# A fused FFN - attention - FFN block on one Trainium2 core: attention's opening in another order

## The chip, the cores and the metric

The kernel runs on one core of a Trainium2 chip. The time is device microseconds (us) of one execution, and lower is better. Engines are named as the profile names them: PE is TensorE (matmuls; PEld its weight loads), DVE is VectorE, ACT is ScalarE, POOL is GpSimd, and SP is SyncE, which here only issues DMAs.

## What is computed

A layer in three parts over 16 sequences of 512 tokens, 256 features each: half of a routed FFN is added, then attention, then half of the same FFN again. Attention has 16 heads of 16 features; each head's score is the sum of its own dot product and of one rotary dot product (32 features) that all heads share.

```python
x = x + 0.5 * ffn(layernorm(x))
x = x + attn(layernorm(x))
x = x + 0.5 * ffn(layernorm(x))

# attn, on its normalised input x
c_kv = x @ W_kv_down                                   # 256 -> 128
k_rope = rotary(c_kv @ W_k_rope)                       # 32 features
k = (c_kv @ W_k_up).reshape(B, T, 16, 16)
v = (c_kv @ W_v_up).reshape(B, T, 16, 16)
q = (x @ W_q).reshape(B, T, 16, 16)
q_rope = rotary(x @ W_q_rope)
scores = einsum('bqhd,bkhd->bhqk', q, k) + einsum('bqr,bkr->bqk', q_rope, k_rope)[:, None]
w = softmax(where(causal, -inf, scores / sqrt(48)))
return einsum('bhqk,bkhd->bqhd', w, v).reshape(B, T, 256) @ W_o
```

## The kernel before

The three parts run one after the other, with a barrier between them. Only `attention_phase` is touched. All order in it is written out by hand: each engine has its own instruction stream, and streams meet in semaphores.

**What is done for a sequence b.** Layer norm: DVE takes statistics (L976, L982), POOL the reciprocal root (`ln`, L905 and L907), DVE applies it (L990) into `xn`. Then ten units of projection, each of which fills one of two PSUM banks (unit number modulo 2): U_XT (0 and 1, transposes of `xn`), U_CKV (2), U_QKR (3, both rotary projections at once), U_Q0 (4), U_K (5 and 6), U_Q1 (7), U_V (8 and 9). PE writes the bank (`project`), ACT copies it out (`copy_out`, L1191). Queries and keys are kept as a high and a low float16 part: ACT writes the high part, DVE subtracts it from the bank (`second_part`, L1023) and with that frees the bank. For the rotary unit DVE makes `rot` in three steps (`rotate`, L1001, L1003, L1010), ACT rounds it (`first_rotary_part`, L1201), POOL makes its low parts (L912, L920).

**Through memory.** The heads have to be laid out again. SP writes q, k_hi and k_lo of the whole sequence to scratch memory (`write_k`, L825; `write_q`, L831), waits for the landing of what it wrote, and reads them back for one group g of four heads at a time into `qs`, `ks_hi` and `ks_lo` (`load_stack`, L844). There are four groups. POOL issues DMAs that copy the rotary rows beside them, for each group too (`load_rope`, L939).

**Maxima and scores.** For each group PE multiplies queries and keys once to find row maxima (`maximum`, L1311) into three banks in turn, and DVE reduces them (L1042). That is 12 units for a group, and one more, the transpose of the previous group's maxima (L1301, L1034), which SP carries to the last row of `qs` (`load_max`, L850 and L852). Then PE makes the scores (L1325, L1327), ACT the exponentials (L1210), POOL masks them (L930), PE weighs v (L1341).

**The order.** Before the loop over sequences (`body`) there is an opening. It does all projections of sequence 0, then those of sequence 1 up to U_K[1], then the maxima of groups 0 and 1 of sequence 0. In the loop, body b makes the scores of sequence b, the maxima two groups ahead, and the projections of sequence b + 2. In the opening PE's stream is:

```python
for u in range(N_U):
    if u == U_QKR:
        pe.wait_ge(set_up, 6)
    project(0, u)
for u in range(U_Q1):
    project(1, u)
for g in range(2):
    stacked(0, g)          # waits for the loads of group g
    for p in range(N_MX):
        if g or p != 2:
            maximum(0, g, p)
```

POOL's stream in the opening, which stays as it is, is `ln(0)`, `part_rotary_q(0)`, `part_rotary_k(0)`, `load_rope(0, 0)`, `ln(1)`, `load_rope(0, 1)`, `load_rope(0, 2)`, and the rotary parts of sequence 1. ACT copies out in the order of unit numbers, in both kernels.

Of the kernel before, what the change touches and what calls it, by code (L numbers as in the profile page):

```python
# [14 lines left out]
P = 128  # L15
# [637 lines left out]
def attention_phase(nc, psum, const, x_in, x_out, w, scratch):  # L653
# [11 lines left out]
    with ctx:  # L665
# [96 lines left out]
        N_LO = 2  # L762
        N_STACK = 2
# [16 lines left out]
        def mx(G, p):  # L780

            if G == 0:
                return p if p < 2 else p - 1
            if G == NG * NB:
                return N_MX * G - 1
            return N_MX * G - 1 + p

# [20 lines left out]
        with nc.Block() as block:  # L808
            @block.sync
            def _(sp):  # L810
# [22 lines left out]

                def load_stack(b, g, first):
                    if g == 0:
                        sp.wait_ge(hi_written, 16 * N_HI * (b + 1))
# [3 lines left out]
                    for dst, key, loaded in ((qs, "q", stack_loaded), (ks_hi, "k_hi", stack_loaded), (ks_lo, "k_lo", score_loaded)):  # L840
                        if key == "k_lo" and g == 0:
                            sp.wait_ge(lo_written, 16 * N_LO * (b + 1))
# [41 lines left out]
                write_k(0)  # L884
                write_q(0)
                for g in range(3):
                    load_stack(0, g, True)
# [84 lines left out]
            def _(dve):  # L972
# [39 lines left out]
                def second_part(b, u):  # L1012
# [4 lines left out]
                    if b and u in (U_Q0, U_K[0]):  # L1017
                        dve.wait_ge(*((hi_written, 16 * N_HI * b), (lo_written, 16 * N_LO * b))[n])
# [119 lines left out]
                second_part(0, U_Q0)  # L1138
                for u in U_K:
                    second_part(0, u)  # L1140
                second_part(0, U_Q1)
                for half in range(2):
                    ln_statistics(1, half)
                ln_combine(1)
                for half in range(2):
                    ln_apply(1, half)
                for part in range(3):
                    rotate(1, part)
                second_part(1, U_Q0)
                second_part(1, U_K[0])  # L1150
                for g in range(2):
                    for p in range(N_MX):
                        if g or p != 2:
                            maximum(0, g, p)
                for b in range(NB):
                    body(b)
# [8 lines left out]
            def _(act):  # L1165
                act.preload_act_table(ACT.Exp)

                def copy_out(b, u):
# [11 lines left out]
                    elif u in (*U_Q, *U_K):  # L1180
                        if u == U_Q0 and b:
                            act.wait_ge(hi_written, 16 * N_HI * b)
# [70 lines left out]
            def _(pe):  # L1253
# [138 lines left out]
                for u in range(N_U):  # L1392
                    if u == U_QKR:
                        pe.wait_ge(set_up, 6)
                    project(0, u)
                for u in range(U_Q1):
                    project(1, u)
                for g in range(2):
                    stacked(0, g)
                    for p in range(N_MX):  # L1400
                        if g or p != 2:
                            maximum(0, g, p)
                pe.wait_ge(row_of_ones, 16)
# [67 lines left out]
```

## Time and profile before

| | before |
|---|---|
| median of 3 runs | 1398.36 us (1397.85 to 1409.02) |
| the profiled execution | 1402.91 us, its span 1400.9 us |
| mean granted TensorE clock | 0.941 of full |
| PE busy | 1214.0 us, 87% of the span |
| DVE busy | 1051.3 us, 75% |
| ACT busy | 763.1 us, 54% |
| POOL busy | 700.1 us, 50% |
| attention, first x load to last store of its result | 247.8 to about 1154 us |

The profile is of one execution. The span is divided by the phases: the first FFN ends at about 247 us, attention runs to about 1154 us, the second FFN takes the rest. Busy time of PE includes matmuls that run at a halved clock, so its share says little of how much work there is. In the rows below, "PEclk" is the granted TensorE clock as a share of full speed (0.50 is 1.2 GHz, 1.00 is 2.4 GHz), and "[idle before <-releaser]" is how long the engine stood still ahead of the instruction and what ended the wait.

### The profile page before, as it was taken

To read this page: it belongs to the slowest core of one execution; us is meant where nothing else is said; L and a number is where in the kernel's file an instruction comes from. 1 tells how busy PE (TensorE), PEld (TensorE's weight loads), DVE (VectorE), ACT (ScalarE), POOL (GpSimd) and SP (SyncE) were. 2 spreads that over 40 slices of the span, in tenths; PEclk is the share of its full clock that TensorE was granted. 3 is DMA by queue.
4 is the path that set the end of the run, shared out by engine and by line. 5 is a ranking of instruction groups with operands and counts; after the bars stand their busy time and mean duration, and the time that the engine had idled before them with its cause. 6 is when DMAs were issued, how large, how long until landed. Compare 5 with 4: busy or idle time off the path is not lost. (4 is left out here: it accounts for less than half of the span.)

```text
span 1400.9 us, 27871 instructions
## 1 busy us (share of the span) xinstructions
PE 1214.0 (87%) x7802; PEld 748.5 (53%) x7802; DVE 1051.3 (75%) x4316; ACT 763.1 (54%) x1698; POOL 700.1 (50%) x1119
## 2 busy tenths in 40 slices
PE   5783995589999999999999999999999976773995
PEld 4663764235555555555555555555555435663773
DVE  6874885368878878878878878887887727874895
ACT  5772663225555555555555555555565536772663
POOL 3774676224444444543553553543544313774776
PEclk9996998669999999999999999999999987996998
DMA  9424563265565555555556556555545318224663
GB/s 315 155 86 148 164 196 108 75 153 151 140 151 160 144 146 161 148 141 166 148 137 170 145 136 169 146 136 159 156 122 156 80 40 266 81 85 141 179 192 96
DMA packets 150664, 204.92 MB, mean 146 GB/s; under 512 B 19738, under 2 KB 125617, under 8 KB 150385
## 3 DMA queue, kind: packets, MB, share of 16 engines
q1 hardware_dynamic: 119312, 116.31, 27.5%
q0 software_dynamic: 28320, 84.18, 23.8%
q10 hardware_dynamic: 2880, 2.66, 0.7%
q8 instruction: 65, 1.06, 0.3%
q14 instruction: 87, 0.70, 0.2%
HBM read 82.70 MB, written 71.86 MB: 110 GB/s over the span
## 5 line engine op out<-in xcount | busy, mean ns | idle before, releaser
L1210 ACT ACTIVATE at_probs<-bank 128x512 f32<-128x512 f32 (+1 forms) x768 | 389.6, 526 | 351.3 <-PE bank L1327 350.8
L1042 DVE CUSTOM_DVE_ANT_0 at_masked<-bank,at_causal 128x128 bf16<-128x128 f32 (+3 forms) x1024 | 460.9, 482 | 102.6 <-PE bank L1311 99.0
L930 POOL TENSOR_SCALAR_AFFINE_SELECT at_probs<-at_probs 128x256 f32<-128x256 f32 x512 | 202.4, 420 | 438.1 <-ACT at_probs L1210 436.7
L1325 PE MATMUL bank<-at_qs,at_ks_hi 97*128 97x512 f16 (+3 forms) x1024 | 310.0, 303 | 5.4 <-ACT at_probs L1210 2.5
L1327 PE MATMUL bank<-at_qs,at_ks_lo 96*128 96x512 f16 (+3 forms) x1024 | 281.8, 301 | 0.0
L1311 PE MATMUL bank<-at_ks_hi,at_qs 96*128 96x128 f16 (+3 forms) x1024 | 267.7, 304 | 5.5 <-DVE at_nmax L1042 3.6
L605 PE MATMUL bank<-ffn_we,f_sxT 128*128 x568 | 157.4, 402 | 11.5 <-issue 8.9
L1325 PEld LDWEIGHTS bank<-at_qs,at_ks_hi 97*128 97x128 f16 x1024 | 99.2, 97 | 114.2 <-issue 47.9
L252 POOL DMA_INDIRECT routed<-f_rows,f_row_i x128 | 124.4, 972 | 67.9 <-DVE f_row_i L435 35.7
L1341 PE MATMUL bank<-at_probs,at_v 128*32 128x512 f32 (+3 forms) x2048 | 152.6, 439 | 2.4 <-POOL at_probs L930 1.4
L1327 PEld LDWEIGHTS bank<-at_qs,at_ks_lo 96*128 96x128 f16 x1024 | 101.0, 99 | 93.9 <-issue 47.8
L1311 PEld LDWEIGHTS bank<-at_ks_hi,at_qs 96*128 96x128 f16 x1024 | 99.7, 98 | 83.3 <-DVE at_nmax L1042 16.1
L562 PE MATMUL bank<-ffn_wg,f_xT 128*128 128x256 f32 x512 | 125.7, 403 | 0.0
L605 PEld LDWEIGHTS bank<-ffn_we,f_sxT 128*128 128x128 f32 x568 | 98.8, 194 | 35.3 <-issue 25.6
L1341 PEld LDWEIGHTS bank<-at_probs,at_v 128*32 128x32 f32 x2048 | 63.6, 110 | 94.0 <-issue 83.3
L562 PEld LDWEIGHTS bank<-ffn_wg,f_xT 128*128 128x128 f32 x512 | 102.4, 205 | 14.3
L340 ACT ACTIVATE f_act_out<-f_pre,f_srow 128x256 f32<-128x256 f32 x142 | 72.1, 508 | 49.8 <-DVE f_pre L515 48.4
L1052 DVE STREAM_TRANSPOSE at_o_T<-bank 128x512 f32<-128x512 f32 x64 | 45.3, 708 | 71.0 <-PE bank L1341 69.3
L550 PE MATMUL bank<-ident,f_xn 128*128 128x128 f32 x256 | 40.1, 307 | 64.2 <-ACT f_xn L296 61.8
L279 POOL DMA_INDIRECT x<-f_y,f_to_i x71 | 72.9, 1027 | 39.9 <-DVE f_y L524 22.6
L279 POOL DMA_INDIRECT out<-f_y,f_to_i x71 | 72.5, 1021 | 39.5 <-DVE f_y L524 24.4
L597 PE MATMUL bank<-ident,f_sxn 128*128 128x128 f32 x284 | 56.9, 285 | 38.1 <-DVE f_sxn L508 38.0
(128 smaller groups left out, 1908.8 us busy)
## 6 DMA issues: line engine op xcount, KB each, us to landing
f_srow<-routed SPq DMA_DIRECT2D x130, 130.0 KB, 2.4
at_qs<-at_rot_q POOLq DMA_DIRECT2D x64, 256.0 KB, 3.2
at_ks_hi<-at_rot_k_hi POOLq DMA_DIRECT2D x64, 256.0 KB, 4.5
at_ks_lo<-at_rot_k_lo POOLq DMA_DIRECT2D x64, 256.0 KB, 5.3
f_rows<-in_x SPq DMA_DIRECT2D x16, 512.0 KB, 8.9
at_x<-x SPq DMA_DIRECT2D x16, 512.0 KB, 4.8
scratch_k_hi<-at_k_hi SPq DMA_DIRECT2D x32, 256.0 KB, 3.3
scratch_k_lo<-at_k_lo SPq DMA_DIRECT2D x32, 256.0 KB, 3.4
```

The lines of the kernel that those rows point to most:

```text
L252: nc.gpsimd.indirect_dma_start(out=routed, out_offset=bass.IndirectOffsetOnAxis(ap=row_i[:, n, t:t + 1], axis=0), in_=rows[:, n, t, :], in ...
L279: nc.gpsimd.indirect_dma_start(out=x_out, out_offset=bass.IndirectOffsetOnAxis(ap=to_i[:, j % SHORT:j % SHORT + 1], axis=0), in_=y[:, j % ...
L340: nc.scalar.activation(act_out[:, j % SHORT, :], pre[:, j % SHORT, :], ACT.Relu, scale=srow[:, j % RING, D + 2:D + 3]).then_inc(act_ready, 1)
L562: last = nc.tensor.matmul(out, xT[:, n % 2, c, t * P:(t + 1) * P], wg[:, c, :], start=c == 0, stop=c == DC - 1)
L605: last = nc.tensor.matmul(product_ps[j % SHORT][:, 0:D], sxT[:, j % SHORT, c, :], we[:, c, bass.ds(column, D)], start=c == 0, stop=c == DC ...
L930: nc.gpsimd.affine_select(out=tiles, in_=tiles, compare_op=ALU.is_ge, fill=0.0, base=0, pattern=[[0, 2], [1, P]], channel_multiplier=-1).t ...
L1042: last = nc.vector.tensor_tensor_reduce(masked[:, (p - (p > 2)) % 2, at:at + n], bank[:, at:at + n], causal[:, T - n:T], 1.0, MASKED, ALU. ...
L1210: nc.scalar.activation(probs[:, g % 2, hq, at:at + n], SC[(s + j) % 2][:, 0:n], ACT.Exp, scale=SCALE).then_inc(probs_ready, 1)
L1311: last = nc.tensor.matmul(out[:, at:at + n], qs[0:KC, slot, i * P:(i + 1) * P], ks_hi[0:KC, slot, 0:n], start=True, stop=True)
L1325: nc.tensor.matmul(bank[:, at:at + n], ks_hi[:, slot, keys], qs[:, slot, kt * P:T], start=True, stop=False)
L1327: last = nc.tensor.matmul(bank[:, at:at + n], ks_lo[:, slot, keys], qs[0:KC, slot, kt * P:T], start=False, stop=True)
L1341: last = nc.tensor.matmul(O[32 * hq:32 * hq + 32, kt * P:T], v[:, b % 2, kt, GH * g + hq, :], probs[:, g % 2, hq, K_OFF[kt]:K_OFF[kt] + K_ ...
```

## The change

Four parts, all in the opening of `attention_phase`. No instruction of the loop over sequences changes; two waits in it compare against another number, since the queries' and keys' high parts of sequence 0 now take four writes and not three.

1. PE projects the rotary unit ahead of U_CKV, for sequence 0 and for sequence 1.
2. SP writes q and k of sequence 0 in two halves of 128 features (`write_half`); the loads of group 0 need only the first half and are issued ahead of the second.
3. DVE does the layer norm of sequence 1 amid the work for sequence 0: its statistics behind `rotate(0)`, its application behind U_K[0]'s second part, ahead of those of U_K[1] and U_Q1.
4. Of sequence 1's projections only U_XT and U_QKR stand ahead of the maxima; U_CKV, U_Q0 and U_K stand among the maxima on PE, and the rotation and the second parts among them on DVE.

```diff
+                def write_half(c):
+
+                    for u in (U_Q[c], U_K[c]):
+                        wait_out(sp, 0, u)
+                    sp.dma_start(scratch["q"][0].rearrange("(c p) s n -> p c s n", p=P)[:, c], q2[:, c]).then_inc(hi_written, 16)
+                    for key, part, written in (("k_hi", k_hi, hi_written), ("k_lo", k_lo, lo_written)):
+                        sp.dma_start(scratch[key][0].rearrange("(c p) s n -> p c s n", p=P)[:, c],
+                                     part[:, c].unsqueeze(1).broadcast_to([P, 2, T])).then_inc(written, 16)
+
                 def load_stack(b, g, first):
-                    if g == 0:
-                        sp.wait_ge(hi_written, 16 * N_HI * (b + 1))
+                    if b == 0 and g == 0:
+                        sp.wait_ge(hi_written, 16 * 2)
+                    elif g == (2 if b == 0 else 0):
+                        sp.wait_ge(hi_written, hi_all(b))
...
-                write_k(0)
-                write_q(0)
-                for g in range(3):
+                write_half(0)
+                load_stack(0, 0, True)
+                write_half(1)
+                for g in range(1, 3):
                     load_stack(0, g, True)
...
-                second_part(0, U_Q0)
-                for u in U_K:
-                    second_part(0, u)
-                second_part(0, U_Q1)
                 for half in range(2):
                     ln_statistics(1, half)
                 ln_combine(1)
+                second_part(0, U_Q0)
+                second_part(0, U_K[0])
                 for half in range(2):
                     ln_apply(1, half)
-                for part in range(3):
-                    rotate(1, part)
-                second_part(1, U_Q0)
-                second_part(1, U_K[0])
+                second_part(0, U_K[1])
+                second_part(0, U_Q1)
                 for g in range(2):
                     for p in range(N_MX):
                         if g or p != 2:
                             maximum(0, g, p)
+                        if g == 0 and p in (0, 1, 3):
+                            rotate(1, (0, 1, 3).index(p))
+                        if (g, p) == (0, 9):
+                            second_part(1, U_Q0)
+                        if (g, p) == (0, 12):
+                            second_part(1, U_K[0])
...
-                for u in range(N_U):
-                    if u == U_QKR:
-                        pe.wait_ge(set_up, 6)
+                for u in U_XT:
                     project(0, u)
-                for u in range(U_Q1):
+                for u in U_XT:
+                    wait_out(pe, 0, u)
+                pe.wait_ge(set_up, 6)
+                project(0, U_QKR)
+                project(0, U_CKV)
+                for u in range(U_Q0, N_U):
+                    project(0, u)
+                for u in U_XT:
                     project(1, u)
+                for u in U_XT:
+                    wait_out(pe, 1, u)
+                project(1, U_QKR)
                 for g in range(2):
                     stacked(0, g)
                     for p in range(N_MX):
                         if g or p != 2:
                             maximum(0, g, p)
+                        if (g, p) in ((0, 3), (0, 6), (0, 9), (1, 0)):
+                            project(1, {(0, 3): U_CKV, (0, 6): U_Q0, (0, 9): U_K[0], (1, 0): U_K[1]}[g, p])
```

DVE, from the rotation of sequence 0 (`at_turned`) to the first maximum (`at_masked`), before:

```order
L1010 TENSOR_TENSOR at_rot<-at_turned 64x512
L1023 TENSOR_TENSOR at_q<-bank,at_q 128x512
L1023 TENSOR_TENSOR at_k_lo<-bank,at_k_hi 128x512 x2
L1023 TENSOR_TENSOR at_q<-bank,at_q 128x512
L976 BN_STATS at_stats<-at_x 128x6 x4
L982 BN_AGGR at_mv<-at_stats 128x2 x4
L990 TENSOR_SCALAR at_xn<-at_x,at_mv,at_rstd 128x256 x4
L1001 TENSOR_TENSOR at_turned<-bank,at_rope 64x512
```

and after:

```order
L1030 TENSOR_TENSOR at_rot<-at_turned 64x512
L996 BN_STATS at_stats<-at_x 128x6 x4
L1002 BN_AGGR at_mv<-at_stats 128x2 x4
L1043 TENSOR_TENSOR at_q<-bank,at_q 128x512
L1043 TENSOR_TENSOR at_k_lo<-bank,at_k_hi 128x512
L1010 TENSOR_SCALAR at_xn<-at_x,at_mv,at_rstd 128x256 x4
L1043 TENSOR_TENSOR at_k_lo<-bank,at_k_hi 128x512
L1043 TENSOR_TENSOR at_q<-bank,at_q 128x512
```

The layer norm of sequence 1 has moved up past the second parts: the statistics past all four, the application past two of them. In the rows of after the line numbers are those of the changed file, some 20 higher.

PE, from the projections of sequence 1 to the first maxima (`at_ks_hi,at_qs`), before:

```order
L1266 MATMUL bank<-ident,at_xn 128x128 x8
L1274 MATMUL bank<-at_xT,at_w_down 128x512 x2
L1274 MATMUL bank<-at_xT,at_w_qkr 128x512 x2
L1274 MATMUL bank<-at_xT,at_w_q 128x512 x2
L1281 MATMUL bank<-at_ckvT,at_w_ku 128x512 x2
L1311 MATMUL bank<-at_ks_hi,at_qs 128x128
```

and after (the maxima between the projections are three units, of 128 and 256, of 384 and of 512 columns):

```order
L1288 MATMUL bank<-ident,at_xn 128x128 x8
L1296 MATMUL bank<-at_xT,at_w_qkr 128x512 x2
L1333 MATMUL bank<-at_ks_hi,at_qs 128x128
L1333 MATMUL bank<-at_ks_hi,at_qs 128x256
L1333 MATMUL bank<-at_ks_hi,at_qs 128x384
L1333 MATMUL bank<-at_ks_hi,at_qs 128x512
L1296 MATMUL bank<-at_xT,at_w_down 128x512 x2
...
L1296 MATMUL bank<-at_xT,at_w_q 128x512 x2
...
L1303 MATMUL bank<-at_ckvT,at_w_ku 128x512
```

Of the five projections of sequence 1 behind its transposes, only the rotary one still stands ahead of the first maximum.

SP, from the first half's writes over the loads of group 0 to the first write of the second half, after:

```order
L844 DMA scratch_q<-at_q 128x1024
L846 DMA scratch_k_hi<-at_k_hi 256x1x512
L846 DMA scratch_k_lo<-at_k_lo 256x1x512
L863 DMA at_qs<-scratch_q 32x4x512
L863 DMA at_ks_hi<-scratch_k_hi 32x4x512
L863 DMA at_ks_lo<-scratch_k_lo 32x4x512
L844 DMA scratch_q<-at_q 128x1024
```

Before, all five writes (two of k_hi, two of k_lo, one of q with twice the rows) stood ahead of the first load. The bytes written and read are the same.

## Rows read from the trace of the kernel before

**Rows 1.** Windows: start:end and length in us, busy us (instructions), PEclk, DMA share, GB/s.

```profile
core 0: us, PE busy (x) PEld busy (x) DVE busy (x) ACT busy (x) POOL busy (x), PEclk, DMA share, GB/s
257.20:277.60 20.40, 16.71 (x33) 7.78 (x33) 4.79 (x8) 5.94 (x11) 5.46 (x6) 0.69 0.26 63
277.60:296.00 18.40, 11.76 (x28) 5.29 (x29) 6.36 (x17) 5.10 (x9) 8.46 (x11) 0.85 0.98 236
296.00:310.10 14.10, 13.13 (x38) 3.55 (x37) 13.48 (x65) 0.64 (x2) 1.87 (x3) 0.50 0.46 113
...
395.70:448.40 52.70, 52.32 (x376) 28.84 (x374) 42.84 (x166) 29.34 (x61) 24.73 (x49) 1.00 0.57 151
```

**Rows 2.** Timeline, sequence 0: start us, us, engine line op out<-in xcount [idle <-releaser].

```profile
257.16 0.38 SPq L818 DMA_DIRECT2D at_x<-x  x1
...
259.94 3.58 PE L1274 MATMUL bank<-at_xT,at_w_down 128*128 128x512 f32 x4 [0.78 <-ACT at_xT L1191]
263.35 1.88 PE L1274 MATMUL bank<-at_xT,at_w_qkr 128*128 128x512 f32 x4
265.37 0.68 DVE L1001 TENSOR_TENSOR at_turned<-bank,at_rope 64x512 f32<-64x512 f32 x1 [8.23 <-PE bank L1274]
...
267.51 0.63 ACT L1201 ACTIVATE at_rot_q<-at_rot 32x512 f16<-32x512 f32 x1 [3.36 <-DVE at_rot L1010]
...
268.21 1.14 POOL L912 TENSOR_TENSOR at_rot_q<-at_rot,at_rot_q 32x512 f16<-32x512 f32 x1 [12.49 <-ACT at_rot_q L1201]
270.56 0.68 DVE L1023 TENSOR_TENSOR at_k_lo<-bank,at_k_hi 128x512 f16<-128x512 f32 x1
...
273.86 0.62 POOL L939 DMA_DIRECT2D at_ks_lo<-at_rot_k_lo  x1
...
276.85 0.69 DVE L1023 TENSOR_TENSOR at_q<-bank,at_q 128x512 f16<-128x512 f32 x1 [2.72 <-ACT at_q L1191]
```

**Rows 3.** Timeline, sequence 1, from its statistics to the first maximum.

```profile
277.46 1.39 DVE L976 BATCH_NORM_STATS2 at_stats<-at_x 128x6 f32<-128x256 f32 x4
277.48 0.60 ACT L1191 ACTIVATE at_v<-bank 128x512 f32<-128x512 f32 x1 [0.66 <-PE bank L1285]
...
279.36 0.23 POOL L905 TENSOR_SCALAR at_veps<-at_mv 128x4 f32<-128x4 f32 x1 [4.88 <-DVE at_mv L982]
...
280.76 1.38 DVE L990 TENSOR_SCALAR at_xn<-at_x,at_mv,at_rstd 128x256 f32<-128x256 f32 x4 [1.49 <-POOL at_rstd L907]
...
283.73 1.90 SPq L844 DMA_DIRECT2D at_ks_hi<-scratch_k_hi  x1
...
294.16 2.07 PE L1281 MATMUL bank<-at_ckvT,at_w_ku 128*128 128x512 f32 x2 [2.25 <-DVE at_q L1023]
296.02 1.27 PE L1311 MATMUL bank<-at_ks_hi,at_qs 96*128 96x128 f16 x4
```

**Rows 4.** Timeline at the end of the opening: the maxima's transpose, its DMA, the first score.

```profile
304.20 0.27 DVE L1034 TENSOR_SCALAR at_nmaxT<-bank 16x128 f16<-16x128 f32 x1
...
308.96 0.63 PE L1325 MATMUL bank<-at_qs,at_ks_hi 97*128 97x512 f16 x1
```

**Rows 5.** DMA issues by line, KB each, us to landing; each fence line from its own short stretch.

```profile
at_x<-x SPq DMA_DIRECT2D x1, 512.0 KB, 3.9
...
scratch_k_hi<-at_k_hi SPq DMA_DIRECT2D x2, 256.0 KB, 5.7
...
scratch_q<-at_q SPq DMA_DIRECT2D x1, 512.0 KB, 4.6
...
at_ks_hi<-scratch_k_hi SPq DMA_DIRECT2D x1, 128.0 KB, 9.0
...
at_ks_hi<-scratch_k_hi SPq DMA_DIRECT2D x1, 128.0 KB, 4.7
```

**Rows 6.** Windows of the loop's first 10 us, columns as in rows 1.

```profile
308.70:314.00 5.30, 5.30 (x19) 2.89 (x19) 4.37 (x19) 2.50 (x5) 0.78 (x2) 0.50 0.46 112
314.00:319.00 5.00, 5.00 (x27) 2.81 (x26) 3.06 (x14) 2.52 (x6) 0.76 (x2) 0.96 0.61 211
```

More of the change, by code:

```diff
@@ L762, in attention_phase @@
         N_LO = 2
+        N_HI_MORE = 1
         N_STACK = 2
@@ L786, in mx, with hi_all @@
             return N_MX * G - 1 + p
+        def hi_all(b):
+            return 16 * (N_HI * (b + 1) + N_HI_MORE)
         def unit(p):
@@ L840, in load_stack @@
                     for dst, key, loaded in ((qs, "q", stack_loaded), (ks_hi, "k_hi", stack_loaded), (ks_lo, "k_lo", score_loaded)):
-                        if key == "k_lo" and g == 0:
+                        if key == "k_lo" and b == 0 and g == 0:
+                            sp.wait_ge(lo_written, 16)
+                        elif key == "k_lo" and g == (2 if b == 0 else 0):
                             sp.wait_ge(lo_written, 16 * N_LO * (b + 1))
@@ L1017, in second_part @@
                     if b and u in (U_Q0, U_K[0]):
-                        dve.wait_ge(*((hi_written, 16 * N_HI * b), (lo_written, 16 * N_LO * b))[n])
+                        dve.wait_ge(*((hi_written, hi_all(b - 1)), (lo_written, 16 * N_LO * b))[n])
                     if u in U_Q:
@@ L1181, in copy_out @@
                         if u == U_Q0 and b:
-                            act.wait_ge(hi_written, 16 * N_HI * b)
+                            act.wait_ge(hi_written, hi_all(b - 1))
                         dst = q2[:, U_Q.index(u), 0, :] if u in U_Q else k_hi[:, U_K.index(u), :]
```

## The prediction

> **What bounds the kernel now.** I read the windows first, one for each piece of attention's opening and one for a loop body in steady state [rows 1]. In the loop PE is busy 52.32 of 52.70 us at full clock: PE is its bound, and nothing in the loop's streams changes. So the whole effect is the time at which the loop starts: whatever the opening saves or loses is carried to the end, unless the first body takes it back. In the opening no engine is the bound. From 257.2 to 277.6 us DVE is busy 4.79 of 20.40 us, from 277.6 to 296.0 us 6.36 of 18.40, and PE 11.76: it is a chain of latencies. From 296.0 to 310.1 us DVE is busy 13.48 of 14.10 us on the maxima: there DVE is the bound.
>
> The timeline then tells which chain. Sequence 0: U_CKV starts at 259.94 and the rotary unit behind it at 263.35, 3.41 us at half clock (from start to start), and the rotation starts at 265.37 [rows 2]. Sequence 1: its statistics start only at 277.46, right behind the last second part of sequence 0 on DVE; then POOL at 279.36, `xn` at 280.76, and U_K[1] runs from 294.16, just ahead of the first maximum at 296.02 [rows 3]. The maxima were not waiting for data: the load of group 0's k_hi, issued at 283.73 [rows 3], took 9.0 us [rows 5], so it was there at 292.7. PE came to them 3.3 us later, with its stream full of sequence 1. The DMA engines meanwhile are 0.98 busy from 277.6 to 296.0 [rows 1]; that is the second thing that can bind.
>
> **The change part by part.**
>
> Rotary first. U_QKR and U_CKV change places, with the same instructions. The rotary bank is ready where U_CKV's was, at about 263.5, and U_CKV's where the rotary one was, at 265.2. The rotation then starts 1.7 us earlier. ACT copies `ckvT` ahead of the rotary parts in both; it now gets it at 265.2 and is done at 265.85, just when `rot` is, so POOL's rotary part starts at about 266.55 for 268.21, 1.66 earlier, and its last `load_rope(0, 0)` issue ends at 272.8 for 274.5 [rows 2]. U_Q0 must wait for the bank of `ckvT` to 265.9, where it followed the rotary unit at 265.1: 0.8 us later, hidden, since ACT is at its three rotary parts of 0.63 us [rows 2] until 267.8. Second parts of U_Q0 and U_K[0] end at about 270.0; before, the latter ended at 271.24 (270.56 + 0.68) [rows 2].
>
> Layer norm of sequence 1. Statistics and their combination (1.39 + 0.38 us, 277.46 to 279.3 before) now run from 265.8 to 267.7, where DVE waits anyway. x of sequence 1 was issued at 257.16 [rows 2] with 3.9 us to landing [rows 5], so it is there. POOL reaches `ln(1)` behind `load_rope(0, 0)` at 272.85, and by the steps of 279.36 to 280.76 `xn` can start 1.4 us later, at 274.25, and ends at 275.65 [rows 3]. This is a new wait: DVE stands still for it, and queued behind it are the second parts of U_K[1] and U_Q1, which free the banks that U_V needs. They end at 276.35 and 277.05 for 277.54 before, 276.85 + 0.69 [rows 2]; the loss hides under the 2 to 3 us that the step before gained. For SP the second half's writes can go at 277.1.
>
> PE to the first maximum. U_V from 276.4: two banks, each with a copy of 0.60 us [rows 3] and bank turns, take to about 279.8. Transposes of sequence 1 in the same two banks, with copies, to 281.1; the rotary unit from there: 3.2 us at half clock, 1.8 at full (it had 1.88 at 263.35) [rows 2]. I take 284.3 as the first maximum's time T0, with 282.9 to 286.2 as bounds by the clock on U_V and the rotary unit. Before it was 296.0: **11.7 us earlier**.
>
> Are the loads there? First half's writes go at 270.0, beside POOL's three rotary copies (270.8 to 272.8). Writes in that company took 5.7 us [rows 5]: landed at about 275.5. Then group 0's two loads. They took between 4.7 us (late, on a calming queue) and 9.0 us behind six rotary copies [rows 5]: 280.5 to 285. POOL's six further copies start at 274.9 now, so the company is much the same. The middle, 283, is under T0, barely. Costed at nothing; the cover is PE's own road to T0, and beyond 284.3 each microsecond counts in full. Group 1's loads stand behind the second half's writes: bytes from 270.8 on are rotary 9 x 256, writes 6 x 256, loads 3 x 384 KB, and at the 236 GB/s of the busy window [rows 1] those ahead of them plus themselves (all but group 2's loads, 4.6 MB) end at about 290.5; PE wants them at about 293.
>
> From T0 to the loop. Before, DVE needed 13.5 us for the maxima [rows 1]. Now three rotation steps and two second parts are among them, five times 0.69: **3.45 us** that lie on DVE, the bound of this stretch. These same five were hidden before. PE's added work (U_CKV 3.4, U_Q0 3.4, U_K 1.7 twice, all at half clock) lies beside it, but in three lumps: at half clock U_CKV keeps DVE some 0.7 us and U_Q0 2.2 us from its next unit, since only three banks of maxima are ahead; at full clock none. PE is dense from 281 on, and in the loop it rose from 0.50 to 0.96 within some 5 us of dense scores [rows 6], so I expect the rise in this stretch, at about 287: U_CKV partly slow, the others fast. I take **1.0 us** (bounds 0 and 3.5).
>
> The transposed maxima of group 0 come at 298.1 in place of 304.2, and the first score came 4.8 us behind them [rows 4]: 302.9 would be enough, and that is about when PE is through with the maxima. So no new wait there.
>
> The first body. If the clock is at full when it starts, the 5.3 us at 0.50 [rows 6] shorten by about 1 us; if DVE-bound maxima of group 1 let it fall, as they ran at 0.50 throughout [rows 1], nothing. I take 0.
>
> Sum: 11.7 - 3.45 - 1.0 = **7.2 us**, so the first score at about 301.7 for 308.96. The profiled execution, 1402.91 us, would be 1395.7; it lay 4.6 us over the median of its runs, and against that median of 1398.36 I forecast **1391.2 us**.
>
> A rule that speaks against the halves: key loads took 9.0 us in the busy stretch and 4.7 in a calmer one [rows 5], while the 512 KB write of q took 4.6 and 256 KB ones 5.7, so the halved size shows no price here. The Trainium skill ("DMA: Bandwidth & Descriptors", Rules for kernel authors) says that two transfers to disjoint halves serialize on the same 16 engines, so that one is to be used, and asks for 1 MiB a transfer. Only q's write is split here, k's were 256 KB already. By the row the split is free; by the page's figures for 1 MB and 64 KB, an estimate would be that 512 KB lose below 1 us in a queue that is not the last to arrive: 7.2 or 6.2 us.
>
> **The rivals.**
>
> *PE-bound interleaving.* The clock stays at half through group 0, or T0 is at its late end: stalls 3.5 us, or T0 286.2. Gain 2.5 to 5.3 us, 1393 to 1396. For it: 0.50 all through the maxima before. Against: PE is now nearly without gaps there. 17%.
>
> *All at full clock.* T0 282.9, no stalls, a faster first body: 13.1 - 3.45 + 1 = 10.7 us, 1387.7. 12%.
>
> *The DMA engines are the bound (the other side).* The loads for group 0 share the engines with POOL's nine copies and the first half's writes; if the sharing is unfair to SP, as their 9.0 us hint [rows 5], they land as late as before. It decides from a landing at 292.6: there the maxima start 3.45 us earlier and DVE's added 3.45 us eat it; with the stalls of 1 us from 291.6. At the old 292.7 the time is up to 4 us longer, 1398 to 1402. For it: DMA share 0.98. Against: the loads are issued 8 us earlier, and what is ahead of them is 1.6 MB, 7 us at 236 GB/s. 5%. The Trainium skill (same page, Issuing engines are not separate DMA queues) says that DMAs of all issuers interleave on the same 16 engines; that is this rival's ground.
>
> *No effect.* The first bodies give it back, for instance by waiting for sequence 2's load or a late rotary copy: 1397 to 1400. I find no wait there that is not shifted with the rest. 4%.
>
> **How the numbers follow.** Forecast, a gain of 5.3 to 10 us: 62%; the rivals 17, 12, 5 and 4%. The range from the full-clock case to the half-clock one, 1386.8 to 1396.6, leaves out the last two and little more. A change of 1% is 14 us, about what a measurement here can tell from none: more than the 11.7 + 1.4 us that the start of the maxima can come forward. So faster by over 1% is 3%, slower by over 1% 2%, and within 1% 95%.
>
> **What would show it.** In the new profile: rotation of sequence 0 at about 263.7; `xn` of sequence 1 at 274.3, with DVE idle ahead of it for POOL; PE's first maximum near 284.3, released by its own work and not by a DMA; five 0.69 us operations in a DVE stretch of about 17.5 to 18 us without long gaps; first score near 301.7; then bodies of the same 52.7 us. The prediction is wrong if the first maximum waits for a load, if DVE's idle time among the maxima is over 3 us, or if the later bodies are longer.

## The result and the profile after

The changed kernel took 1391.47 us (median of 13 runs, 1387.78 to 1395.03), the kernel before beside it 1399.63 us (13 runs, 1397.19 to 1409.02). The ratio is 0.9934, with a 95% interval of 0.9917 to 0.9951: faster by 0.7%, inside the 1% that was called no change, as forecast. 1391.2 us was predicted. That the two times agree within 0.3 us is partly luck: the prediction is 7.2 us under a median of 3 runs, 1398.36 us; beside the 13 runs of the kernel before, the gain is 8.2 us.

The profiled execution has a span of 1389.1 us for 1400.9. Not all of the 11.8 us is the change's. Attention's first transpose starts at 254.57 us for 257.19 before, behind an FFN phase that nothing touched. So I count every time below **from the first transpose of sequence 0** in the same profile.

| from the first transpose, us | before | predicted | after |
|---|---|---|---|
| rotary part on POOL | 11.02 | 9.4 | 9.99 |
| `xn` of sequence 1 | 23.57 | 17.1 | 17.73 |
| U_V of sequence 0 | 18.78 | 19.2 | 19.76 |
| group 0's k_hi landed | 35.5 | 23.3 to 27.8 | 26.7 |
| first maximum on PE | 38.83 | 27.1 (25.7 to 29.0) | 27.59 |
| first maximum on DVE to first score | 12.37 | 16.8 | 15.92 |
| first score | 51.77 | 44.5 | 43.88 |
| store of the last sequence's result | 896.73 | | 888.52 |

The first score comes 7.9 us earlier and the last store of attention 8.2 us. The phase after it takes 246.0 us for 247.0.

The opening in windows, with columns as in rows 1 (start:end, length, busy us of PE, PEld, DVE, ACT and POOL, PEclk, DMA share, GB/s):

```profile
254.60:275.00 20.40, 14.31 (x30) 6.53 (x31) 7.71 (x19) 5.95 (x10) 9.48 (x13) 0.75 0.37 98
275.00:282.10 7.10, 6.32 (x20) 4.17 (x19) 0.00 (x0) 2.39 (x4) 1.01 (x2) 0.71 1.00 217
282.10:290.30 8.20, 7.05 (x27) 3.13 (x25) 7.58 (x28) 3.05 (x5) 3.11 (x3) 1.00 1.04 247
290.30:298.40 8.10, 5.56 (x19) 1.63 (x19) 8.10 (x40) 0.60 (x1) 2.20 (x4) 0.86 0.52 108
383.70:436.40 52.70, 52.29 (x377) 28.84 (x376) 42.84 (x168) 29.35 (x61) 24.67 (x49) 1.00 0.58 151
```

The stretch of 18.40 us in which neither PE nor DVE was full [rows 1] has shrunk to the 7.10 us of the second line. In the third and fourth, the maxima with five operations among them, DVE is busy 15.68 of 16.30 us: it is still the bound of this stretch. PEclk is 1.00 in the third line, where the projections stand among the maxima, for 0.50 all through the maxima before. The last line is a loop body in steady state: PE 52.29 of 52.70 us, as before.

The timeline of the same stretch (start us, us, engine line op, then what ended the wait), to lay beside rows 2 and 3:

```profile
261.21 0.68 DVE L1021 TENSOR_TENSOR at_turned<-bank,at_rope 64x512 f32<-64x512 f32 x1 [6.69 <-PE bank L1296]
...
264.56 1.15 POOL L932 TENSOR_TENSOR at_rot_q<-at_rot,at_rot_q 32x512 f16<-32x512 f32 x1 [11.45 <-ACT at_rot_q L1223]
...
271.84 1.86 SPq L863 DMA_DIRECT2D at_ks_hi<-scratch_k_hi  x1
...
272.30 1.38 DVE L1010 TENSOR_SCALAR at_xn<-at_x,at_mv,at_rstd 128x256 f32<-128x256 f32 x4 [4.08 <-POOL at_rstd L927]
...
274.33 3.78 PE L1307 MATMUL bank<-at_w_vu,at_ckvT 128*128 128x256 f32 x8 [4.07 <-DVE at_k_lo L1043]
...
280.37 1.95 PE L1296 MATMUL bank<-at_xT,at_w_qkr 128*128 128x512 f32 x4 [0.78 <-ACT at_xT L1213]
...
282.16 0.71 PE L1333 MATMUL bank<-at_ks_hi,at_qs 96*128 96x128 f16 x4
282.53 0.29 DVE L1062 CUSTOM_DVE_ANT_0 at_masked<-bank,at_causal 128x128 bf16<-128x128 f32 x1 [7.65 <-PE bank L1333]
...
298.45 0.59 PE L1347 MATMUL bank<-at_qs,at_ks_hi 97*128 97x512 f16 x1
```

The new wait is there as foreseen: DVE stands 4.08 us for POOL's `rstd`, and PE stands 4.07 us behind it for a bank. The first maximum starts with no wait for a load. But it was close. The load of group 0's k_hi, issued at 271.84:

```profile
at_ks_hi<-scratch_k_hi SPq DMA_DIRECT2D x1, 128.0 KB, 9.4
```

It landed at 281.24, 0.9 us ahead of PE.

A third road is close too: the row of maxima that SP carries to `qs`. DVE copied group 0's transposed maxima out at 39.0 us, and the first score followed 4.9 us later, with PE standing 0.04 us ahead of it. SP issued the row's read 1.4 us ahead of that score; before, it was 3.1 us ahead, and in e6 and e7 below, where PE does wait for the row, 1.5 to 1.6 us.

### The profile page after: what moved, and what is told of

It is laid out like the page before. It is cut to its first block and busy times, and to the rows that moved or that the text cites. A ratio compares the mean times of both kernels' runs of the same rounds, so it can differ in the third digit from the quotient of the medians.

```text
span 1389.1 us, 27874 instructions
## 1 busy us (share of the span) xinstructions
PE 1204.8 (87%) x7802; PEld 746.4 (54%) x7802; DVE 1051.3 (76%) x4316; ACT 763.7 (55%) x1698; POOL 700.0 (50%) x1119
## 3 DMA queue, kind: packets, MB, share of 16 engines
q1 hardware_dynamic: 119328, 116.31, 27.6%
## 5 line engine op out<-in xcount | busy, mean ns | idle before, releaser
L1333 PE MATMUL bank<-at_ks_hi,at_qs 96*128 96x128 f16 (+3 forms) x1024 | 264.3, 300 | 7.2 <-DVE at_nmax L1062 6.8
L605 PE MATMUL bank<-ffn_we,f_sxT 128*128 x568 | 157.9, 403 | 10.6 <-issue 8.6
L340 ACT ACTIVATE f_act_out<-f_pre,f_srow 128x256 f32<-128x256 f32 x142 | 72.2, 508 | 47.2 <-DVE f_pre L515 45.4
L279 POOL DMA_INDIRECT x<-f_y,f_to_i x71 | 72.6, 1023 | 38.7 <-DVE f_y L524 22.5
```

Of the source, the lines that this page charges most:

```text
L279: nc.gpsimd.indirect_dma_start(out=x_out, out_offset=bass.IndirectOffsetOnAxis(ap=to_i[:, j % SHORT:j % SHORT + 1], axis=0), in_=y[:, j % ...
L340: nc.scalar.activation(act_out[:, j % SHORT, :], pre[:, j % SHORT, :], ACT.Relu, scale=srow[:, j % RING, D + 2:D + 3]).then_inc(act_ready, 1)
L605: last = nc.tensor.matmul(product_ps[j % SHORT][:, 0:D], sxT[:, j % SHORT, c, :], we[:, c, bass.ds(column, D)], start=c == 0, stop=c == DC ...
L1333: last = nc.tensor.matmul(out[:, at:at + n], qs[0:KC, slot, i * P:(i + 1) * P], ks_hi[0:KC, slot, 0:n], start=True, stop=True)
```

## Experiments

The first four undo one part each (e2 only its half for sequence 0; the rotary unit's place in sequence 1 was not tested by itself). Then come one part alone, and edits that go further. All are timed beside the kernel before. The first score's time is 43.88 and 42.66 us in the two profiles of the changed kernel and 40.23 and 40.65 in the two of e7, so steps of over some 1.5 us can be read there. For the second profile of the changed kernel 43.9 us within 0.7 was expected, a miss by 0.5 us; its ratio, 0.9936, is in the 0.993 to 0.996 that was expected.

Where that difference starts can be read. In the eleven profiles that have the rotary unit first, the granted clock rose from 0.50 to 1.00 between 5.6 and 8.8 us after the first transpose, and POOL's rotary part came between 9.1 and 10.6 us, always later where the clock rose later (5.6 and 9.12 us in e1, 6.2 and 9.42 in the changed kernel's second profile, 7.5 and 9.98 in its first, 8.8 and 10.62 in e8). So a profile is best compared with one whose clock rose at the same time, or counted from the rotary part. The medians of 4 to 13 runs carry several us of noise from phases that nothing touches (last section).

| kernel | k_hi of group 0 landed | first maximum | first score | last store | ratio to before (95%) |
|---|---|---|---|---|---|
| before | 35.5 | 38.8 | 51.8 | 896.7 | 1 |
| the changed kernel | 26.7 | 27.6 | 43.9 | 888.5 | 0.9934 (0.9917 to 0.9951) |
| the same, again | 26.1 | 26.4 | 42.7 | 887.5 | 0.9936 (0.9911 to 0.9960) |
| e1, whole writes | 36.3 | 36.3 | 53.4 | 896.9 | 1.0014 (0.9991 to 1.0037) |
| e2, U_CKV first | 23.4 | 29.0 | 45.4 | 890.5 | 0.9939 (0.9922 to 0.9956) |
| e3, no interleaving | 27.1 | 35.3 | 48.1 | 887.7 | 0.9963 (0.9944 to 0.9982) |
| e4, late norm | 23.6 | 28.2 | 44.7 | 888.8 | 0.9942 (0.9919 to 0.9966) |
| e10, halves alone | 23.9 | 39.6 | 52.5 | 895.2 | 1.0003 (0.9988 to 1.0018) |
| e8, copies held | 23.8 | 28.5 | 44.9 | 886.6 | 0.9927 (0.9904 to 0.9949) |
| e5, POOL's norm first | 27.6 | 27.6 | 44.6 | 888.6 | 0.9917 (0.9895 to 0.9938) |
| e6, e5 + copies held | 22.8 | 23.1 | 40.9 | 882.0 | 0.9929 (0.9904 to 0.9953) |
| e7, e6 + bank freed | 22.5 | 22.5 | 40.2 | 885.0 | 0.9913 (0.9887 to 0.9939) |
| e7 again | 22.5 | 22.5 | 40.7 | 884.7 | 0.9928 (0.9905 to 0.9952) |
| e9, e7, group 2 held | 26.3 | 26.3 | 43.5 | 886.8 | 0.9946 (0.9925 to 0.9966) |

### e1: part 2 undone

```diff
...
-                write_half(0)
-                load_stack(0, 0, True)
-                write_half(1)
-                for g in range(1, 3):
+                write_k(0)
+                write_q(0)
+                for g in range(3):
```

Left out of the diff are the waits, which go back to the numbers of the kernel before.

> The changed kernel with part 2 undone: q and k of sequence 0 are written whole, as before, and group 0's loads wait for all of it. All times from the first transpose of sequence 0. Theory (the halves are what lets the maxima start; PE's road to them is not enough alone): the last write is issued behind U_Q1's second part, at about 21 to 22 us, group 0's k_hi lands at 33 to 36 us for 26.7, the first maximum moves from 27.6 to about 34.5 with PE idle some 7 us for a load, and the first score from 43.9 to about 51, where it stood before the change (51.8): the time is within 1.5 us of the kernel before. Rival (PE's own chain sets the first maximum, the loads are hidden anyway): first maximum 27.6, first score 43.9, time as the changed kernel, 8 us under before.

Measured: the first maximum at 36.3 us, and this is how its row reads in e1 (timeline):

```profile
292.60 0.50 PE L1328 MATMUL bank<-at_ks_hi,at_qs 96*128 96x128 f16 x2 [9.88 <-DMA at_ks_hi<-scratch_k_hi]
```

PE stood 9.88 us for the load. The time is 1401.0 us beside 1400.55 for the kernel before: without the halves the other three parts bring nothing, and the first score is 1.6 us later than before. The theory holds; the rival (loads hidden anyway) falls. The first score came 2.4 us later than I expected: 1.8 us of it at the first maximum, and the stretch from there to the first score took 17.1 us, where the changed kernel needs 16.3. PE came out of its wait at half clock; what that cost is told under e5.

### e10: part 2 alone

The kernel before, with only `write_half` and its waits.

> The kernel before with part 2 alone (writes in halves). Theory (there PE comes to the maxima at 38.8 us behind all of sequence 1, and the loads are there at 35.5 already): the loads land some 9 us earlier, at 24 to 28, the first maximum stays at 38.8 within 0.4, time as before within 1 us. Rival (the halves are worth by themselves what undoing them cost, 9 us): a time near the changed kernel's.

Measured: the load landed 11.7 us earlier, the first maximum didn't come earlier, and the ratio is 1.0003. The theory holds, though two numbers are outside it: the load gained more than the 9 us expected, and the first maximum came at 39.6 us, 0.8 later than before, of which 0.6 us is there at POOL's rotary part already (11.7 for 11.0 us). The halves are worth nothing by themselves and everything together with the rest. Parts that clear one road each don't add up: the later of two roads decides.

### e2: U_CKV first again, for sequence 0

```diff
-                for u in U_XT:
+                for u in (*U_XT, U_CKV):
                     project(0, u)
-                for u in U_XT:
-                    wait_out(pe, 0, u)
                 pe.wait_ge(set_up, 6)
                 project(0, U_QKR)
-                project(0, U_CKV)
```

> The changed kernel with U_CKV ahead of the rotary unit for sequence 0 alone (part 1 half undone). Theory: POOL's rotary part starts 1.0 us later (11.0 for 10.0 us from the first transpose), and with it the norm of sequence 1 behind it on POOL, its application, the bank of U_V and the first maximum: 28.6 for 27.6, time +1.0 us. Rival (it is absorbed, since ACT copies ckvT first in either order): 0. Rival (the full 1.7 us between the two units is carried): +1.7.

Measured: POOL's rotary part at 11.1 us for 10.0, U_V at 20.9 for 19.8, the first maximum at 29.0 for 27.6, the first score at 45.4 for 43.9: 1.1 us at the source, 1.4 to 1.5 us at the end. That lies between the theory (1.0) and the second rival (1.7), but the two profiles of the changed kernel differ by as much. The clock rose at 6.2 us in e2 and in the changed kernel's second profile, and against that one the source moves 1.7 us, the second rival's number. Over all profiles POOL's rotary part came at 11.0 to 11.7 us in the three with U_CKV first (before, e2, e10; mean 11.3) and at 9.1 to 10.6 in the eleven with the rotary unit first (mean 9.8). So it is not absorbed, and the theory's 1.0 is too little. How much of it reaches the first score (1.5 or 2.7 us, by the profile) is open: in e2 the clock was at half from 13 to 16 us too.

The load is worth a look here. Nothing was held back, and it took 5.9 us for 9.4:

```profile
at_ks_hi<-scratch_k_hi SPq DMA_DIRECT2D x1, 128.0 KB, 5.9
```

POOL was later in e2, and issued its next copy 1.3 us behind the load; in the changed kernel that was 0.4 us.

### e3: part 4 undone

Sequence 1's U_CKV, U_Q0 and U_K, and DVE's five operations, stand ahead of the maxima again.

> The changed kernel with part 4 undone: U_CKV, U_Q0 and both U_K of sequence 1, the rotation and the two second parts all stand ahead of the maxima again. Theory: the first maximum comes 8.4 to 10 us later (36 to 37.6 from the first transpose), the maxima then take 12.4 us to the first score and not 16.3: first score at 48.4 to 50 for 43.9, time +4.5 to +6 us. Rival (the five operations among the maxima cost as much as they save): 0 to 1.

Measured: the first maximum at 35.3 us (7.7 later), first maximum on DVE to first score 12.37 us, as in the kernel before to the hundredth, the first score at 48.1, 4.2 us later than in the changed kernel; the ratio is 0.9963 for 0.9934. So interleaving is worth about 4 us, just under the 4.5 to 6 that I expected, and the first maximum came 0.7 us ahead of its range too. The row of the first maximum has no wait; PE came to it out of U_K[1], 8 us after the load. Its profiled execution reached the last store early (887.7), with a loop 5 us shorter than in the changed kernel; its median, 1396.07 us, doesn't show that.

### e4: part 3 undone

```diff
-                for half in range(2):
-                    ln_statistics(1, half)
-                ln_combine(1)
                 second_part(0, U_Q0)
                 second_part(0, U_K[0])
-                for half in range(2):
-                    ln_apply(1, half)
                 second_part(0, U_K[1])
                 second_part(0, U_Q1)
+                for half in range(2):
+                    ln_statistics(1, half)
+                ln_combine(1)
+                for half in range(2):
+                    ln_apply(1, half)
```

> The changed kernel with part 3 undone: all norm work of sequence 1 on DVE stands behind the four second parts again. Theory (the early norm waits for POOL at the head of DVE's stream and holds back the banks that U_V needs, so it gives nothing): xn starts some 2.5 us later, but U_V 4.4 us earlier; first maximum at 25.9 to 27.6 us from the first transpose for 27.6, time -1.7 to 0 us. Rival (as the prediction had it, the norm's start is what moves sequence 1's chain): first maximum 2.5 us later or more, time +2.5.

Measured: `xn` at 20.4 us for 17.7, U_V at 15.7 for 19.8, the first maximum at 28.2 for 27.6, the first score at 44.7 for 43.9. Neither theory's number. Against the first profile of the changed kernel, whose clock rose at about the same time (7.5 us, 7.7 in e4), the early norm is worth 0.6 to 0.8 us, not 2.5. The two profiles of the changed kernel differ by more, and against the second it would be 1.8 to 2.1; but it doesn't cost anything. Why the first maximum came no earlier, though U_V did, is in PE's timeline of e4:

```profile
268.87 1.03 PE L1307 MATMUL bank<-at_w_vu,at_ckvT 128*128 128x256 f32 x4
270.45 1.13 PE L1307 MATMUL bank<-at_w_vu,at_ckvT 128*128 128x256 f32 x4 [0.55 <-DVE at_q L1043]
275.14 1.94 PE L1288 MATMUL bank<-ident,at_xn 128*128 128x128 f32 x8 [3.56 <-DVE at_xn L1010]
277.86 3.73 PE L1296 MATMUL bank<-at_xT,at_w_qkr 128*128 128x512 f32 x4 [0.78 <-ACT at_xT L1213]
281.41 0.73 PE L1333 MATMUL bank<-at_ks_hi,at_qs 96*128 96x128 f16 x4
```

U_V ran at full clock here (1.03 and 1.13 us for a unit; 3.78 us for both in the changed kernel), and the transposes could start 1.4 us earlier. But PE had then stood 3.56 us, the clock fell to half (PEclk 0.50 in the window from 275.1 to 281.4), and the rotary unit took 3.73 us for 1.95. In the changed kernel the idle time and the half clock fall on U_V instead. The clock took back what the order gave.

### e8: the rotary copies of groups 1 and 2 held back

```diff
                 load_rope(0, 0)
                 ln(1)
+                pool.wait_ge(stack_loaded[0], 16 * N_STACK)
                 for g in range(1, 3):
                     load_rope(0, g)
```

> The changed kernel with only this: the rotary copies of groups 1 and 2 wait until group 0's loads have landed. Theory (in the changed kernel PE's road is the later by 0.9 us): the loads land 3 to 4 us earlier, first maximum stays at 27.6 us from the first transpose within 0.3, time the same. Rival (the DMA engines were the bound of the first maximum): it comes earlier by what the loads gain.

Measured: the load took 5.9 us for 9.4 and landed 2.9 us earlier.

```profile
at_ks_hi<-scratch_k_hi SPq DMA_DIRECT2D x1, 128.0 KB, 5.9
```

The first maximum came at 28.5 us, not earlier. That is 0.9 us late, outside the 0.3 expected, but the clock rose late in e8 (8.8 us); counted from POOL's rotary part it is 17.9 us in e8 and 17.6 in the changed kernel. So in the changed kernel PE's own road was the later one, by 0.9 us, and the DMA engines were not its bound. The load's length is a matter of the company it has.

### e5, e6 and e7: both roads at once

e5 moves one step on POOL, e6 adds e8's wait, and e7 frees the bank for U_V first.

```diff
                 part_rotary_k(0)
-                load_rope(0, 0)
                 ln(1)
+                load_rope(0, 0)
+                pool.wait_ge(stack_loaded[0], 16 * N_STACK)
...
+                second_part(0, U_K[1])
                 for half in range(2):
                     ln_apply(1, half)
-                second_part(0, U_K[1])
```

> The changed kernel with one POOL step moved: the norm of sequence 1 ahead of the first three rotary copies. Times from the first transpose of sequence 0. Theory (two things end close together, PE's road at 27.5 and group 0's k_hi at 26.7 us): DVE's wait for POOL falls from 4.1 to 1.4 us, PE is ready for the maxima at 23 to 25 us, and waits for the load: first maximum 26.7 to 27.6, time -0.9 to 0 us. Rival (PE's road alone binds): 2.6 to 4.4 us less.

Measured in e5: `xn` at 14.9 us for 17.7, and the first maximum where it was, at 27.6, now with this row:

```profile
284.30 0.50 PE L1333 MATMUL bank<-at_ks_hi,at_qs 96*128 96x128 f16 x2 [4.57 <-DMA at_ks_hi<-scratch_k_hi]
```

PE was 4.57 us earlier and gave it all to the load, which took 10.7 us. As the theory had it. Only 2.9 of the 4.57 us are the earlier `xn`. The rest is the clock: PE had stood only 1.47 us, and U_V ran at full clock, 1.99 us for 3.78:

```profile
273.66 1.99 PE L1307 MATMUL bank<-at_w_vu,at_ckvT 128*128 128x256 f32 x8 [1.47 <-DVE at_k_lo L1043]
```

The first score, however, came at 44.6 us for 43.9. After the wait of 4.57 us the maxima began at half clock, as the window of their first 3.2 us shows (columns as in rows 1):

```profile
284.30:287.50 3.20, 3.20 (x7) 1.71 (x8) 2.60 (x9) 0.00 (x0) 0.00 (x0) 0.50 1.00 239
```

PE, slower at its projections, now kept DVE waiting. From the first maximum of group 0 to the last of group 1 DVE took 17.2, 17.2 and 17.4 us in e1, e5 and e9, where PE had stood for the load, with 1.0 to 1.2 us idle; in the other eight profiles with the interleaved order it took 16.3 us, with 0.2 us idle. So a load that comes late costs its wait and some 1 us more.

> As e5, and the six rotary copies of groups 1 and 2 wait on POOL until group 0's loads have landed. Theory: without that company the loads land at 22.5 to 24 us, the first maximum comes at 23.3 to 25, and with the same 16.3 us behind it the first score at 39.6 to 41.5: 2.5 to 4.3 us less than the changed kernel. Rival (the loads take 9.4 us for other reasons than sharing): first maximum at 26.7 or later. Rival (the held copies come too late for group 1): the first maximum is early, but PE waits for a copy at group 1, and the first score is where it was.

Measured in e6: with the load at 22.8 us the first maximum comes at 23.1, 0.2 us ahead of its range, and the first score at 40.9, inside what was expected: 2.9 us under the changed kernel. But the stretch between them took 17.8 us, not the 16.3 expected, with a new wait of 1.55 us ahead of the first score; e7 below shows which. The same hold that did nothing in e8 gives 4.5 us on the first maximum over e5.

> As e6, and on DVE U_K[1]'s second part ahead of the norm's application, so that the bank for U_V is free some 1.8 us earlier. Theory: first maximum 0 to 1.5 us earlier than in e6, at 22.5 to 24 us from the first transpose, unless the load binds; time equal or up to 1.5 us less than e6. Rival (the second bank, of U_Q1, is what U_V waits for): no difference.

Measured in e7: first maximum 22.5, first score 40.2, in line. U_V came 2.0 us earlier than in e6, so the rival falls, but the first maximum only 0.6 us earlier: it comes right at the load's landing again (22.5 us). From the first maximum on DVE to the first score it takes 17.4 us, and 17.7 in its second profile, where the changed kernel takes 15.9. The rows of the first score (PE) and of the maxima's row (SP) in that second profile say why:

```profile
297.88 0.59 PE L1348 MATMUL bank<-at_qs,at_ks_hi 97*128 97x512 f16 x1 [1.84 <-DMA at_qs<-scratch_nmax]
```

```profile
291.51 0.31 SPq L869 DMA_DIRECT2D scratch_nmax<-at_nmaxT  x1
296.25 0.27 SPq L871 DMA_DIRECT2D at_qs<-scratch_nmax  x1
```

The read may go when the 4 KB write of the maxima has landed, which took 4.7 us in this profile, 3.1 in the changed kernel and 1.3 before. Not all of that is the held copies' doing. In the changed kernel the write already has company, POOL's three copies for group 3. In e7 the last held copy and a load of group 2 are in flight beside these, and that adds 1.4 to 1.6 us. So the wait of 1.5 us (1.8 in the second profile) goes with holding the copies; holding group 3's too, which would test it, wasn't tried.

> e7 once more, beside the changed kernel on the same chip. Theory: its first score comes at 40.2 us from the first transpose within 0.7, 3.6 less than the changed kernel's, and nothing in the loop takes that back: the time is 2.5 to 4.5 us under the changed kernel's. Rival (the first body gives it back, as equal medians of 4 runs could mean): 0 to 1 us.

Beside the changed kernel on one chip: 1387.78 us (6 runs) for 1390.22 us (7 runs), 2.4 us less, which is just under the expected range, and the intervals of the ratios 0.9928 and 0.9936 overlap almost wholly. In the two profiles of each the first score comes 2.0 to 3.7 us earlier and the last store 2.5 to 3.8 us. Counted from POOL's rotary part, the first score comes 2.4 to 3.3 us earlier. I take e7 for faster by 2 to 3 us on the strength of the traces; the timing alone doesn't show it.

### e9: only group 2's copies held

> As e7, but only group 2's rotary copies are held until group 0's loads have landed; group 1's go at once. Theory (in e7 the row of maxima came 1.5 us late for the first score, since six late copies crowd its small write): group 0's loads land about 1.5 to 2 us later than in e7 (24 to 24.5 us from the first transpose), and the wait of 1.5 us for the row shrinks to under 0.5: first score within 0.7 us of e7's, 39.5 to 40.9. Rival (the row's wait has another cause): it stays 1.5 us and the first score comes at 41.7 or later.

Measured: a miss. The load took 9.9 us, and PE stood 4.5 us for it; the first maximum came at 26.3 and the first score at 43.5 us. The wait for the maxima's row is gone, but all of it came 3 to 4 us later than in e7, and the write had only two other copies beside it, so this doesn't tell what caused the wait in e7. Three copies of 256 KB issued right behind group 0's load are nearly as much in its way as six: 9.9 us here, 10.7 in e5, where all six follow from the same moment.

## Why the prediction was right

**The bound.** "The whole effect is the time at which the loop starts" holds: 7.9 us at the first score, 8.2 at the last store, and from first score to last store 845.0 us before and 844.6 after.

**Rotary first.** The rotation came 6.6 us from the first transpose for 6.5 predicted. POOL's part came 0.6 us later than predicted, because U_CKV was not wholly at full clock (2.47 us, where the unit in that place had 1.88): the clock rose at 7.5 us for 6.0 before. In the second profile, where it rose at 6.2, POOL's part came at 9.42, as predicted. So the 1.66 us of the prediction stand; the profiles with equal clock in e2 give 1.7.

**The norm.** The new wait and what is queued behind it were as described: DVE 4.08 us, U_V at 19.76 for 19.2. The prediction booked `xn`'s 6 us as part of the road without saying what it was worth; by e4 it is worth 0.6 to 0.8 us at equal clock (at most 2.1), for without it U_V runs in the gap.

**To the first maximum.** 11.2 us earlier for 11.7 predicted. That they are so close is luck, for three errors nearly cancelled. U_V began 0.6 us late. From there to the rotary unit it took 6.0 us for 4.7, with U_V at half clock (3.78 us). From the rotary unit to the first maximum it took 1.8 us for 3.2: the sum has it at half clock, and it ran at full, since the clock rose between the two. The prediction's bounds for both terms hold.

**The loads.** "283, under T0, barely" was right in kind: on that scale the load landed at 283.9 and PE came at 284.8. The writes of the first half landed sooner (2.8 us for k_hi, for 5.7 of rows 5), and the load took 9.4 us, longer than the 7.5 that the middle implies. e1 shows what hung on it: all of the gain. The Trainium skill ("DMA: Bandwidth & Descriptors", Rules for kernel authors) would have one transfer instead of two to disjoint partition halves, since both run on the same 16 engines. Here each half spans all 128 partitions, so the rule bears on it only by that reason. The split costs nothing that can be measured (e10, 1.0003) and lets the first load go 8.5 us earlier. That DMAs of all issuers interleave on the same 16 engines (the Trainium skill, same page, Issuing engines are not separate DMA queues) the runs bear out: SP's load took 5.6 to 5.9 us with POOL's copies held, 9.3 to 10.7 us beside them.

**From there to the loop.** 3.45 us for the five operations: measured +3.55 us in all. (DVE's stretch from its first maximum to its last was 16.3 us for 12.95 before; "17.5 to 18" was too long by a microsecond or more.) The term of 1.0 us for waiting on PE's lumps was mis-sized, it measured 0.1: the clock was at full already when they came, from 24.5 us on, where I had put its rise at about 30. Its size was right for the case that didn't come: where the maxima's first 3 us ran at half clock (e1, e5, e9) they took 0.9 to 1.1 us more. This 0.9 us, and 0.2 us less from the first maximum on PE to the one on DVE, outweigh the 0.5 us by which the first maximum came late, so the first score was 0.6 us earlier than predicted.

**The row of maxima.** Here the prediction contradicts itself. It has the transposed maxima at 298.1 and the first score no earlier than 302.9 by them, and calls that no new wait, while its sum has the first score at 301.7. By its own figures the row would have been 1.2 us late. Measured on that scale, the transposed maxima came at 296.2, 4.9 us ahead of the first score, with PE standing 0.04 us: this road was the bound as nearly as PE's own, and in e6 and e7 it became the bound.

**The rivals.** The half-clock case did not come: the clock was at full all through group 0's maxima. (Its least gain is 2.85 us by its own terms, not 2.5.) Of the full-clock case the missing stalls came true; the rest did not, since U_V ran at half and the clock fell again in group 1's maxima, so that the first body began at 0.50 as before. The DMA case came near, 0.9 us from being the bound. e1 shows what a late load costs, though there it is late for its writes and not for its company: 8.7 us on the first maximum, and with 1401.0 us a time inside the 1398 to 1402 that this rival gave.

## What to carry to other kernels

When a stage starts at the later of two roads, here PE's stream and a load through memory, work out when each arrives, since clearing one alone gives nothing (e10, e5) and losing one costs everything (e1). Expect the next road right behind: with both cleared, a third, the row of maxima, was the bound (e6, e7). Work moved from an idle stretch into one where its engine is the bound costs its full duration; it pays as long as it frees more than that ahead. A load that just makes it deserves a look at what other queues issue in the microsecond behind it; what is put off for its sake is then in the way of a later transfer. Before two profiles are compared, look at when the clock rose in each.

## What the runs showed of the hardware

- The same 128 KB load from scratch memory took 2.8 us with only the load of q beside it (e1), 5.6 to 5.9 us with POOL's next copies held (e6 to e8), and 9.3 to 10.7 us with three or six copies of 256 KB issued from 0.0 to 0.4 us behind it (the changed kernel, e3, e5, e9). What seems to matter is how close behind they come, held or not: 5.9 us with the first of six at 1.3 us (e2), 6.2 us with it at 3.0 us (e4). The number mattered less (9.9 us with three in e9, 10.7 with six in e5).
- A 4 KB write to scratch memory took 1.3 us with nothing else in flight (before, e3, e10), 2.6 to 3.2 us beside two or three 256 KB copies (the changed kernel, e1, e2, e4, e5, e8, e9), and 4.5 to 4.7 us where older copies and loads were in flight as well (e6, e7).
- The granted clock rose from 0.50 to 1.00 at 5.6 to 8.8 us after the first transpose, in profiles whose instructions up to there are the same. That alone moved POOL's rotary part by 1.5 us.
- With short waits the clock stayed up: in e5, where PE stood 1.47 us ahead of U_V, it was 1.00 from 7 us to the first maximum, and U_V and the rotary unit took 1.99 and 1.96 us; in the changed kernel, where PE stood 4.07 us ahead of U_V, this unit took 3.78.
- PE's clock made orders equal that aren't so by work: 3.56 us of idle PE in e4 were followed by transposes and a rotary unit at half clock, the latter 3.73 us for 1.95.
- Equal streams differ. In the profiles of all these kernels the loop, from first score to last store, took 839.6 to 845.1 us, attention's first transpose, behind the first FFN, came 253.2 to 259.7 us into the span, and what follows the last store took 241.4 to 249.0 us. What lies behind that is open; none of the runs was aimed at it. It is why steps under some 3 us were read from the opening's timeline and not from medians.
